# An LSTM and a GRU in 32 parallel stretches: sums of input products kept in memory, and the work moved to make room for it

## The chip, the cores and the metric

The kernel runs on all 8 cores of one Trainium2 chip, one program on every core. Two cores hold the two sequences of the batch, the other six run the same program on zeros. The metric is the device time in microseconds (us) of the slowest core.

## The reference

`x` has the shape (2, 2048, 512). An LSTM of width 512 runs over the 2048 steps and its output is added to `x`; a GRU of width 512 runs over that sum, with its own output added again.

```python
# LSTM, per step; c starts at 0, h at cond_1024
a = x_t @ Wx + b + h @ Wh               # 4 gates of 512 columns: i f o g
c = sigmoid(f) * c + sigmoid(i) * tanh(g)
h = sigmoid(o) * tanh(c)
# GRU, per step, on x + (the LSTM's output); h starts at 0
z = sigmoid([x_t, h] @ Wz + bz);  r = sigmoid([x_t, h] @ Wr + br)
cand = tanh([x_t, r * h] @ Wh + bh)
y_t = (1 - z) * h + z * cand
h = tanh(y_t @ Wp + bp) if t % 4 == 3 and t < T - 1 else y_t
```

## The kernel before

**Stretches.** The sequence is cut into 32 stretches (`SEGS`) of 64 steps (`L`), and all 32 are stepped at once, as the columns of the moving operand. A stretch starts from a state that isn't known, so each layer first runs a warm-up: the LSTM 40 steps (`LSTM_WARM`) on the end of the stretch before, the GRU 24 steps (`GRU_WARM`), which here are the first 24 positions of its own stretch, done again at the end as steps 64 to 87. The same inputs thus go through the same input weights twice: LSTM steps 0 to 39 use the positions of steps 64 to 103 of the stretch before, and GRU steps 64 to 87 those of steps 0 to 23.

**Precision.** Weights and states are split into two f16 parts, high and low. A `product` is one gate of one layer: 16 tiles of 128x128 weights, each as a high and a low part, each multiplied with a moving operand of 64 columns (32 high, 32 low). That makes 32 matmuls; a rough product (`parts` 1: LSTM steps below `LSTM_ROUGH` = 20, GRU steps below `GRU_ROUGH` = 8) leaves the low part of the weights out and has 16. A gate's bank in PSUM holds three slots for each row tile: high sum, low sum, bias. VectorE adds the three (`total`, L842), and ScalarE applies tanh (L510).

**The stages and TensorE's written order.**
1. Loading and scales: VectorE takes the largest of each weight piece (`piece_largest`, L775), ScalarE makes its high part (`high`, L506, 128x2048), VectorE its low part (`low`, L819), for the 8 LSTM pieces.
2. LSTM warm-up, steps 0 to 39: `lstm_h_products(i)`, `lstm_x_products(i + 1)`. VectorE also prepares the 7 GRU pieces here, behind the state of each step: maxima in steps 20 to 26, scales in step 27, low parts in steps 28 to 34 (`gru_weights`).
3. Joint stage, j = 0 to 63, LSTM step i = 40 + j beside GRU step q = j - 1:

```python
gru_rz(q)                   # R and Z products with the state
lstm_h_products(i)
gru_c(q)
if j + 1 < L: lstm_x_products(i + 1)
if gru_prop(q): gru_p(q)    # every fourth step
for g in (R_, Z_, C_): gru_x_products(g, j)
```

4. The tail, GRU steps 63 to 87 alone: `gru_rz(q)`, x product of C, `gru_c(q)`, x product of R for q + 1, `gru_p(q)` every fourth step, x product of Z for q + 1.

**POOL** (GpSimd) works in written order too: in the warm-up only `split_x(i + 1)` in step i (L625 and L627: the two parts of the LSTM's next input); in the joint stage `make_x1(j)` (L644: input plus LSTM state, which is the GRU's input), `split_x1(j)`, `make_keep` (L654), and the output (L659, L663).

Of the kernel before, what the change touches and what calls it, by code (L numbers as in the profile page):

```python
# [5 lines left out]
P = 128  # L6
# [15 lines left out]
GRU_ROUGH = 8  # L22
# [3 lines left out]
COLS = N * SEGS  # L26
HALVES = (slice(0, N // 2), slice(N // 2, N))
# [18 lines left out]
MAX_STEPS = range(LSTM_ROUGH, LSTM_ROUGH + PIECES - LSTM_PIECES)  # L46
SCALE_STEP = MAX_STEPS.stop
SPLIT_STEPS = range(SCALE_STEP + 1, SCALE_STEP + 1 + PIECES - LSTM_PIECES)

# [5 lines left out]
def segments_kernel(nc, x, h0, weights, biases, x1_store, out):  # L55
# [10 lines left out]
    with ExitStack() as ctx:  # L66
# [3 lines left out]
        def sem(name):  # L70
# [27 lines left out]
        h_half = sb("h_half", [P, N, SEGS])  # L98
# [24 lines left out]
        piece_max = sb("piece_max", [P, PIECES])  # L123
# [7 lines left out]
        weight_scale = sb("weight_scale", [P, 2])  # L131
# [15 lines left out]
        x_split, x_ready, x_used, h_high, h_ready = (sem(f"l_{n}") for n in ("x_split", "x_ready", "x_used", "h_high", "h_ready"))  # L147
        gate_mm, gate_sum, gate_tanh, uv_made, c_made, c_tanh, o_made, x1_made = (
            sem(f"l_{n}") for n in ("gate_mm", "gate_sum", "gate_tanh", "uv_made", "c_made", "c_tanh", "o_made", "x1_made"))
        x1_split, x1_ready, x1_used, g_high, g_ready, g_half = (  # L150
            sem(f"g_{n}") for n in ("x1_split", "x1_ready", "x1_used", "high", "ready", "half"))
# [6 lines left out]
        halves_ready, g_summed, out_made, out_stored = (sem(f"g_{n}") for n in ("halves_ready", "summed", "out_made", "out_stored"))  # L158
        near_made, near_mm, verdict = (sem(n) for n in ("all_near_made", "all_near_mm", "verdict"))
# [6 lines left out]
                 "r_tanh", "z_tanh", "cand_tanh", "p_tanh", "half_made", "rh_high", "rh_ready", "za_made", "keep_made",  # L166
# [22 lines left out]
        def fast_tiles(g, tiles, halved):  # L189
            return bank(fast_bank(g, tiles.start, halved))[:, tiles]  # L190
# [25 lines left out]
        def groups(main):  # L216
            return L // CHUNK if main else 0

# [33 lines left out]
        def _(sp):  # L252
# [5 lines left out]

            for k in range(L // CHUNK):
                q = GRU_WARM + k * CHUNK  # L260
                sp.wait_ge(out_made, (k + 1) * CHUNK)
                if k:
                    sp.wait_ge(out_stored, 16 * k)
                half = (k % 2) * CHUNK
                sp.dma_start(out[:, q % L * COLS:(q % L + CHUNK) * COLS],
                             y[:, half:half + CHUNK, :, :].rearrange("p t n s -> p (t n s)")).then_inc(out_stored, 16)
# [32 lines left out]
        def _(pe):  # L299
# [7 lines left out]
            def product(out_tile, bounds, piece, state, first, last, rough, ready=None, made=None):  # L307
                begins, ends = bounds
                parts = 1 if rough else 2
                for half in range(2):  # L310
                    if ready:
                        pe.wait_ge(ready[0], ready[1] + half)
                    for m in range(N):
                        for n in range(N)[HALVES[half]]:
                            for w in range(parts):
                                ins = mm(out_tile(m)[:, 0:2, :].rearrange("p k s -> p (k s)"),  # L316
                                         part(piece, w)[:, n * D + m * P:n * D + (m + 1) * P],
                                         state[:, n, :, :].rearrange("p k s -> p (k s)"),
# [12 lines left out]
            def lstm_x_products(i):  # L331
                pe.wait_ge(x_ready, i + 1)
                for k, g in enumerate(LSTM_ORDER):
# [4 lines left out]
                    ins = product(lambda m: bank(g)[:, m], ONE_BANK, lstm_x(g), x_parts[:, i % 2], True, False, i < LSTM_ROUGH)  # L338
                ins.then_inc(x_used, 1)

            def lstm_h_products(i):
                pe.wait_ge(h_ready, i + 1)
                for g in LSTM_ORDER:
                    if i == 0:
                        pe.wait_ge(low_made, lstm_h(g) + 1)
                    product(lambda m: bank(g)[:, m], ONE_BANK, lstm_h(g), h_parts, False, True, i < LSTM_ROUGH).then_inc(gate_mm, 1)

            def gru_product(g, q, piece, state, first, last, ready=None, made=None):
                halved = q >= HALVED
                return product(lambda m: bank(fast_bank(g, m, halved))[:, m], TWO_BANKS if halved and g != Z_ else ONE_BANK,  # L350
                               piece, state, first, last, q < GRU_ROUGH, ready, made)

            def gru_x_products(g, q):
                if g == R_:
                    pe.wait_ge(x1_ready, q + 1)
                if q == HALVED:
                    pe.wait_ge(halves_ready, 1)
# [3 lines left out]
                ins = gru_product(g, q, gru_x(g), x1_parts[:, q % 2], True, False)  # L361
                if g == C_:
                    ins.then_inc(x1_used, 1)
# [981 lines left out]
```

## Time and profile before

| | |
|---|---|
| Time of three runs | 1371.39 us median (1371.35 to 1371.8) |
| The profiled execution | 1372.89 us |
| Its span, slowest core (core 1) | 1371.2 us (the others 1364.7 to 1368.3) |
| Share of the span | TensorE 89%, VectorE 67%, ScalarE 28%, POOL 21% |
| Matmuls | 40868 |
| Chain that ended last | TensorE 77%, VectorE 14%, ScalarE 4% |

PE is TensorE's matmuls, PEld its weight loads, DVE VectorE, ACT ScalarE. In a row of a timeline the first number is the start in us from the span's start, the second the length; in square brackets stands for how long the engine had been idle before it and what ended that. Merged rows (x64) hold neighbours of one kind.

### The profile page before, as it was taken

The numbers are of one execution on the slowest core, as the hardware profiler recorded it, in microseconds if no ns is written. First come the engines' busy times: TensorE is split into PE (matmuls) and PEld (weight loads), VectorE is DVE, ScalarE is ACT, GpSimd is POOL, SyncE is SP. The second block draws the span as 40 slices with busy tenths as digits, with TensorE's granted clock in tenths as the row PEclk, the third lists the DMA queues.
The fourth block names the chain that finished last, engine by engine and source line by source line (L and its number), as shares of the span: only waits on it lengthen the run. The fifth ranks groups of instructions, "written<-read, shape, count | busy, mean of one in ns | idle before, by whom it ended". The sixth has DMA issues, their size and how long they took to land.

```text
span 1371.2 us, 87518 instructions; the slowest of 8 cores (1364.7 to 1371.2 us)
## 1 busy us (share of the span) xinstructions
PE 1217.6 (89%) x40868; PEld 1206.1 (88%) x40868; DVE 913.8 (67%) x2627; ACT 379.0 (28%) x964; POOL 294.0 (21%) x671
## 2 busy tenths in 40 slices
PE   0167799999999999999999999999999999787785
PEld 0157799999999999999999999999999999677775
DVE  4977778875876665656566565656565666566665
ACT  0333322442332222322222232322222222222222
POOL 0011100311222212111222222222222222222222
PEclk9999999999999999999999999999999999999998
DMA  9800000000000000000000000000000000000000
GB/s 280 302 2 4 3 5 4 5 5 5 5 5 4 5 5 5 5 5 5 5 12 12 4 13 12 4 12 5 12 12 5 12 12 4 11 11 11 18 12 13
DMA packets 5268, 29.82 MB, mean 22 GB/s; under 512 B 800, under 2 KB 800, under 8 KB 2848
## 3 DMA queue, kind: packets, MB, share of 16 engines
q1 hardware_dynamic: 4896, 24.14, 5.4%
q8 instruction: 322, 5.28, 1.6%
q14 instruction: 50, 0.41, 0.1%
HBM read 19.94 MB, written 4.19 MB: 18 GB/s over the span
## 4 chain that ended last, share of the span: by engine, by line
PE 77%; DVE 14%; ACT 4%; POOL 2%; issue 2%; DMA 1%; DVEq 0%; POOLq 0%; SPq 0%; ACTq 0%
PE ps L316 77%; DVE pre L842 3%; DVE g_pre L842 2%; ACT g_gates L510 2%; DVE arena L819 1%; DVE piece_max L775 1%; DMA xs<-in_x 1%; ACT gates L510 1%; POOL keep L654 1%; POOL x_parts L627 1%; DVE rh L924 1%; DVE rh_parts L929 1%; DVE largest L796 1%; ACT za L540 1%; DVE h_parts L895 1%
## 5 line engine op out<-in xcount | busy, mean ns | idle before, releaser
L316 PE MATMUL ps<-x_parts,arena 128*128 128x64 f16 x20096 | 625.1, 194 | 49.0 <-POOL x_parts L627 38.3
L316 PEld LDWEIGHTS ps<-x_parts,arena 128*128 128x128 f16 x20096 | 604.6, 98 | 55.4 <-POOL x_parts L627 41.1
L316 PE MATMUL ps<-h_parts,arena 128*128 128x64 f16 x12032 | 370.3, 193 | 31.4 <-DVE h_parts L895 22.3
L316 PEld LDWEIGHTS ps<-h_parts,arena 128*128 128x128 f16 x12032 | 359.4, 98 | 34.2 <-DVE h_parts L895 24.6
L842 DVE TENSOR_REDUCE g_pre<-ps 128x128 f32<-128x384 f32 (+1 forms) x340 | 161.8, 491 | 269.2 <-PE ps L316 269.2
L842 DVE TENSOR_REDUCE pre<-ps 128x128 f32<-128x384 f32 x416 | 225.4, 553 | 61.7 <-PE ps L316 60.5
L510 ACT ACTIVATE g_gates<-g_pre,back_half 128x128 f32<-128x128 f32 (+1 forms) x200 | 75.8, 389 | 520.9 <-DVE g_pre L842 520.9
L510 ACT ACTIVATE gates<-pre,back_half 128x128 f32<-128x128 f32 x312 | 125.3, 402 | 261.1 <-DVE pre L842 258.4
L316 PE MATMUL ps<-g_parts,arena 128*128 128x64 f16 x4704 | 152.7, 193 | 5.0 <-DVE g_parts L964 4.5
L316 PEld LDWEIGHTS ps<-g_parts,arena 128*128 128x128 f16 x4704 | 144.2, 98 | 5.7 <-issue 5.3
L625 POOL CAST x_parts<-xs 128x128 f16<-128x128 f32 (+1 forms) x192 | 57.9, 302 | 282.4 <-PE ps L316 245.0
L627 POOL TENSOR_TENSOR x_parts<-xs,x_parts 128x128 f16<-128x128 f32 (+1 forms) x192 | 94.3, 491 | 15.6
L644 POOL TENSOR_TENSOR xs<-h_lstm,xs 128x128 f32<-128x128 f32 x64 | 35.9, 560 | 279.3 <-DVE h_parts L893 279.3
L654 POOL TENSOR_TENSOR keep<-za,h 128x128 f32<-128x128 f32 x66 | 30.1, 455 | 303.5 <-ACT za L540 303.5
L316 PE MATMUL ps<-rh_parts,arena 128*128 128x64 f16 x2688 | 93.0, 193 | 1.4 <-DVE rh_parts L929 1.3
L316 PEld LDWEIGHTS ps<-rh_parts,arena 128*128 128x128 f16 x2688 | 84.5, 98 | 1.6 <-DVE rh_parts L929 1.4
L510 ACT ACTIVATE g_gates<-g_pre,back 128x128 f32<-128x128 f32 (+1 forms) x140 | 50.5, 379 | 106.6 <-DVE g_pre L842 106.6
L957 DVE TENSOR_TENSOR fresh<-zc,g_gates 128x128 f32<-128x128 f32 (+1 forms) x112 | 49.5, 449 | 5.9 <-ACT g_gates L510 5.9
L510 ACT ACTIVATE gates<-pre,back 128x128 f32<-128x128 f32 x104 | 41.8, 402 | 29.3 <-DVE pre L842 27.6
L305 PE MATMUL ps<-identity,spread 128*128 128x128 bf16 x3 | 0.8, 258 | 52.8 <-DVE spread L767 52.8
L316 PE MATMUL ps<-prop_parts,arena 128*128 128x64 f16 x1344 | 43.2, 193 | 4.9 <-DVE prop_parts L1004 2.7
L305 PEld LDWEIGHTS ps<-identity,spread 128*128 128x128 bf16 x3 | 0.3, 102 | 52.9 <-issue 28.8
(86 smaller groups left out, 787.9 us busy)
## 6 DMA issues: line engine op xcount, KB each, us to landing
arena<-in_weights SPq DMA_DIRECT2D x15, 1024.0 KB, 34.2
xs<-in_x SPq DMA_DIRECT2D x1, 4096.0 KB, 17.4
out<-y SPq DMA_DIRECT2D x16, 256.0 KB, 2.5
h_raw<-in_h SPq DMA_DIRECT2D x1, 2.0 KB, 1.7
bias_raw<-in_biases SPq DMA_DIRECT2D x1, 16.0 KB, 3.2
```

The source lines that it names most:

```text
L316: ins = mm(out_tile(m)[:, 0:2, :].rearrange("p k s -> p (k s)"), part(piece, w)[:, n * D + m * P:n * D + (m + 1) * P], state[:, n, :, :].r ...
L510: return nc.scalar.activation(dst, src, ACT.Tanh, scale=scale)
L540: nc.scalar.activation(za[:], g_gates[:, Z_], ACT.Copy, scale=-0.5, bias=0.5).then_inc(za_made, 1)
L625: g.tensor_copy(hi, src).then_inc(high, 1)
L627: g.tensor_tensor(lo, src, hi, ALU.subtract).then_inc(ready, 1)
L644: g.tensor_tensor(xs[:, j], h_lstm[:, (LSTM_WARM + j) % 2], xs[:, j], ALU.add).then_inc(x1_made, 1)
L654: g.tensor_tensor(keep[:], za[:], before, ALU.mult).then_inc(keep_made, 1)
L775: return v.tensor_reduce(out=piece_max[:, i:i + 1], in_=arena[:, i + SHIFT, :], axis=AX.X, op=ALU.max, apply_absolute_value=True)
L796: chain(v.tensor_reduce(out=largest[:, 0:1], in_=flat, axis=AX.X, op=ALU.max, apply_absolute_value=True))
L819: v.scalar_tensor_tensor(out=part(i, 1), in0=arena[:, i + SHIFT, :], scalar=weight_scale[:, layer:layer + 1], in1=part(i, 0), op0=ALU.mult ...
L842: v.tensor_reduce(out=dst, in_=tiles.rearrange("p m k s -> p m s k"), axis=AX.X, op=ALU.add).then_inc(done, by)
L957: v.tensor_tensor(fresh[:, tiles], zc[:, tiles], g_gates[:, C_, tiles], ALU.mult).then_inc(fresh_made, 1 if halved else 2)
```

## The change

- **LSTM inputs kept.** In warm-up steps 20 to 39 the x products stop short of the h products: VectorE adds bias, high and low sum of each gate into a fourth slot of the bank (`keep_x`, 4 sums behind the state of the step), the h products overwrite the two sums, and the gate's total takes the last three slots. ScalarE copies the fourth slot to an SBUF ring (`take`), SP stores it in DRAM. In LSTM steps 84 to 103 there are no x products and no `split_x`: the sums come back by DMA, and ScalarE copies them into the fourth slot (`lstm_put_back`, 4 copies behind the tanh of the cell).
- **GRU inputs kept.** In steps 0 to 23 VectorE sums the x products of the three gates to the ring (`keep_inputs`), ScalarE puts them back to the bank (`put_back`), SP stores them; steps 64 to 87 have neither x products nor `split_x1`, but the copies.
- **Rough GRU products.** `GRU_ROUGH` goes from 8 to 12, and `gru_product` is rough only where `q < GRU_ROUGH and not first`; the h products now pass `kept_input(q)` as `first`.
- **Weight preparation moved.** Maxima in halves of a piece, the GRU's in steps 0 to 13; scales in step 20; the high part in every second step from 21 to 33; the low part there on POOL, as two instructions of 128x2048.
- **Smaller.** `h_half` and its instruction go (a factor moves into one weight scale). The slots lie slot first, so the moving sums are written 32 + 32 columns apart. Warm-up inputs come from the stretch's own positions, and the state is shifted by one stretch at step 39.

```diff
-GRU_ROUGH = 8
+GRU_ROUGH = 12
+KEPT_RING = 4
-MAX_STEPS = range(LSTM_ROUGH, LSTM_ROUGH + PIECES - LSTM_PIECES)
-SCALE_STEP = MAX_STEPS.stop
-SPLIT_STEPS = range(SCALE_STEP + 1, SCALE_STEP + 1 + PIECES - LSTM_PIECES)
+MAX_STEPS = range(0, 2 * (PIECES - LSTM_PIECES))
+SCALE_STEP = LSTM_ROUGH
+SPLIT_STEPS = range(SCALE_STEP + 1, SCALE_STEP + 1 + 2 * (PIECES - LSTM_PIECES), 2)
...
+        def slots(b):
+
+            return ps[:, b, :].rearrange("p (k m s) -> p k m s", k=4, m=N)
...
+        FIRST_KEPT = L - LSTM_WARM + LSTM_ROUGH
+        def lstm_keeps(i):
+
+            return LSTM_ROUGH <= i < LSTM_WARM
+        def lstm_kept(i):
+
+            return i >= LSTM_WARM + FIRST_KEPT
+        def kept_input(q):
+
+            return q < GRU_WARM or q >= L
...
 # TensorE
+                    if lstm_keeps(i - 1):
+                        pe.wait_ge(x_taken, 4 * (i - 1 - LSTM_ROUGH) + k + 1)
...
+                    if lstm_keeps(i):
+                        pe.wait_ge(x_summed, 4 * (i - LSTM_ROUGH) + k + 1)
+                    if lstm_kept(i):
+                        pe.wait_ge(x_kept, 4 * (i - LSTM_WARM - FIRST_KEPT) + k + 1)
...
-                               piece, state, first, last, q < GRU_ROUGH, ready, made)
+                               piece, state, first, last, q < GRU_ROUGH and not first, ready, made)
...
-                gru_product(R_, q, gru_h(R_), state, False, True, ready, r_mm)
+                gru_input(R_, q)
+                gru_product(R_, q, gru_h(R_), state, kept_input(q), True, ready, r_mm)
...
-                if j + 1 < L:
+                if j + 1 < L and not lstm_kept(i + 1):
                     lstm_x_products(i + 1)
...
             for q in range(L - 1, GRU_STEPS):
                 gru_rz(q)
-                if q >= HALVED:
-                    gru_x_products(C_, q)
                 gru_c(q)
-                more = q + 1 < GRU_STEPS
-                if more:
-                    gru_x_products(R_, q + 1)
                 if gru_prop(q):
                     gru_p(q)
-                if more:
-                    gru_x_products(Z_, q + 1)
...
 # ScalarE
+            def take(i, k):
+
+                n = i - LSTM_ROUGH
+                if n >= KEPT_RING:
+                    act.wait_ge(x_stored, 16 * (n - KEPT_RING + 1))
+                act.wait_ge(gate_sum, 4 * i + k + 1)
+                nc.scalar.copy(kept[:, n % KEPT_RING, k], slots(LSTM_ORDER[k])[:, 3]).then_inc(x_taken, 1)
...
             for i in range(LSTM_WARM):
                 for k in range(4):
                     lstm_gate(i, k)
+                    if lstm_keeps(i) and k:
+                        take(i, k - 1)
                 lstm_cell(i)
+                if lstm_keeps(i):
+                    take(i, 3)
                 if i in SPLIT_STEPS:
                     high(LSTM_PIECES + SPLIT_STEPS.index(i))
...
 # POOL
+            def low(i):
+                raw = arena[:, i + SHIFT, :]
+                pool.wait_ge(high_made, i + 1)
+                g.tensor_scalar(raw, raw, scale_of(i), None, ALU.mult).then_inc(piece_scaled, 1)
+                pool.wait_ge(piece_scaled, i - LSTM_PIECES + 1)
+                g.tensor_tensor(part(i, 1), raw, part(i, 0), ALU.subtract).then_inc(low_made, 1)
...
             for i in range(LSTM_WARM):
                 split_x(i + 1)
+                if i in SPLIT_STEPS:
+                    low(LSTM_PIECES + SPLIT_STEPS.index(i))
...
 # VectorE
+            def keep_x(i):
+
+                for k, g in enumerate(LSTM_ORDER):
+                    dve.wait_ge(x_mm, 4 * i + k + 1)
+                    fast_total(slots(g)[:, 3], slots(g)[:, 0:3], x_summed)
...
+            def keep_inputs(q):
+                if q >= KEPT_RING:
+                    dve.wait_ge(kept_stored, 16 * (q - KEPT_RING + 1))
...
+                for g in (R_, Z_, C_):
+                    dve.wait_ge(x1_mm, 3 * q + 1 + g)
+                    fast_total(kept[:, q % KEPT_RING, g], fast_slots(0, g, WHOLE[0], False), kept_made)
```


## Rows read from the trace of the kernel before

**Rows 1.** By stretch: stretch, length, busy us (count) per engine, granted clock, DMA.
```profile
75.50:176.80 101.30, 78.70 (x2432) 74.31 (x2432) 76.51 (x210) 34.34 (x95) 15.58 (x38) 1.00 0.01 3
176.80:332.00 155.20, 155.15 (x5312) 155.16 (x5313) 116.88 (x266) 51.21 (x112) 22.07 (x40) 1.00 0.02 5
...
884.30:1153.20 268.90, 267.75 (x9124) 266.96 (x9121) 167.44 (x480) 70.62 (x185) 69.18 (x158) 1.00 0.03 9
...
1177.70:1362.00 184.30, 144.83 (x4736) 141.31 (x4736) 121.76 (x540) 49.52 (x154) 51.92 (x118) 0.99 0.03 11
```

**Rows 2.** A rough LSTM step in order of time: start, length, operation.
```profile
176.41 0.38 DVE L895 TENSOR_TENSOR h_parts<-h_lstm,h_parts 128x128 f16<-128x128 f32 x1
177.53 0.56 DVE L842 TENSOR_REDUCE pre<-ps 128x128 f32<-128x384 f32 x1 [0.73 <-PE ps L316]
```

**Rows 3.** Order of time in a full LSTM warm-up step.
```profile
188.83 2.28 DVE L775 TENSOR_REDUCE piece_max<-arena 128x1 f32<-128x2048 f32 x1
189.93 3.90 PE L316 MATMUL ps<-h_parts,arena 128*128 128x64 f16 x128
193.66 3.90 PE L316 MATMUL ps<-x_parts,arena 128*128 128x64 f16 x128
195.05 0.29 ACT L510 ACTIVATE tanh_c<-cell 128x128 f32<-128x128 f32 x1
```

**Rows 4.** Order of time around the second layer's scales, on VectorE.
```profile
241.10 0.15 DVE L781 TENSOR_REDUCE group_max<-piece_max 128x1 f32<-128x7 f32 x1
244.64 1.48 DVE L842 TENSOR_REDUCE pre<-ps 128x128 f32<-128x384 f32 x3
```

**Rows 5.** Groups on POOL and DVE by line: busy us, mean ns, idle.
```profile
L627 POOL TENSOR_TENSOR x_parts<-xs,x_parts 128x128 f16<-128x128 f32 x152 | 65.5, 431 | 12.4
L625 POOL CAST x_parts<-xs 128x128 f16<-128x128 f32 x152 | 45.5, 299 | 17.5 <-PE ps L316 13.4
L663 POOL TENSOR_SCALAR y<-y_sum,state_back 128x128 f32<-128x128 f32 x64 | 38.6, 603 | 6.3
L819 DVE SCALAR_TENSOR_TENSOR arena<-arena,weight_scale 128x2048 f16<-128x2048 f32 x15 | 35.2, 2382 | 7.3 <-ACT arena L506 7.3
```

**Rows 6.** Order of time where a GRU weight piece is split.
```profile
247.88 1.99 ACT L506 ACTIVATE arena<-arena,weight_scale 128x2048 f16<-128x2048 f32 x1
249.90 2.48 DVE L819 SCALAR_TENSOR_TENSOR arena<-arena,weight_scale 128x2048 f16<-128x2048 f32 x1 [0.90 <-ACT arena L506]
250.31 2.33 POOL L627 TENSOR_TENSOR x_parts<-xs,x_parts 128x124 f16<-128x124 f32 x1
```

**Rows 7.** TensorE, two joint steps with rough GRU products.
```profile
341.89 3.90 PE L316 MATMUL ps<-h_parts,arena 128*128 128x64 f16 x128
352.16 3.90 PE L316 MATMUL ps<-h_parts,arena 128*128 128x64 f16 x128
```

**Rows 8.** The last joint step, on core 0.
```profile
1151.54 3.90 PE L316 MATMUL ps<-h_parts,arena 128*128 128x64 f16 x128
1159.37 2.97 PE L316 MATMUL ps<-x_parts,arena 128*128 128x64 f16 x96 [3.00 <-POOL x_parts L627]
1159.57 0.29 DVE L964 TENSOR_TENSOR g_parts<-h,g_parts 128x128 f16<-128x128 f32 x1
```

**Rows 9.** The same products on core 1 and on core 7.
```profile
1161.29 5.30 PE L316 MATMUL ps<-x_parts,arena 128*128 128x64 f16 x96 [3.00 <-POOL x_parts L627]
...
1158.82 4.47 PE L316 MATMUL ps<-x_parts,arena 128*128 128x64 f16 x96 [3.00 <-POOL x_parts L627]
```

**Rows 10.** Order of time in one step of the GRU's tail.
```profile
1224.81 2.03 PE L316 MATMUL ps<-g_parts,arena 128*128 128x64 f16 x64
1228.52 0.34 DVE L949 TENSOR_SCALAR zc<-g_gates,half_scale 128x128 f32<-128x128 f32 x1 [0.47 <-ACT g_gates L510]
1230.58 0.21 DVE L964 TENSOR_TENSOR g_parts<-h,g_parts 128x64 f16<-128x64 f32 x1
1232.11 1.07 PE L316 MATMUL ps<-g_parts,arena 128*128 128x64 f16 x31
```

## What was predicted before the kernel ran

> **What bounds the kernel now.** I read the windows by stretch first. From 176.8 to 332.0 us (full LSTM warm-up) TensorE is busy all the time: 155.15 us for 5312 matmuls, 29.2 ns each. The late joint stretch is full too (267.75 of 268.9), but the rough warm-up (78.7 of 101.3) and the tail (144.8 of 184.3) are not [rows 1]. Only in the full stretches does a matmul taken out pay 29.2 ns; elsewhere a chain sets the step. So the timeline came next, one step of each stage: what ends last there, and what ends last once the removed work is gone.
>
> **The count.** LSTM steps 84 to 103 lose 4 x products of 32 matmuls: 2560, or 74.8 us at 29.2 ns. GRU steps 64 to 87 lose 3: 2304, or 67.3 us. On the other side, in `gru_product` a product is rough only if `not first`. The x products pass `True` as `first`, the h products now pass `kept_input(q)`, true for q below 24, and the P product passes `True`: no GRU product is rough any more, whatever `GRU_ROUGH` says. Steps 0 to 7 gain 96 matmuls each, and two P products 16.
>
> **Term A, start and rough warm-up: +4.8 us.** Maxima in halves: a half should take some 1.2 us of the 2.28 [rows 3]; 8 more instructions ahead of the first product, 0.5 us. In rough steps 0 to 13 VectorE's half now stands between `h_parts` (start 176.41) and the first gate's total (177.53), where it sat idle for 0.73 us [rows 2]; 1.2 us in there puts the total off by 0.31 us, and the rough step is a chain through VectorE: 14 x 0.31 = 4.3.
>
> **Term B, step 20: +2.5 us.** The scale chain holds VectorE from 241.10 to 244.64 [rows 4]. Before, it followed right behind the state; now four `keep_x` sums stand ahead of it, and TensorE's `max_spread`, which waits in order behind the x products, holds the h products. 2.0 us of sums plus 0.8 to the spread, against a start 0.3 us earlier than the x products' end.
>
> **Term C, the kept sums in steps 20 to 39: +2 us.** A full step is 7.46 us (189.93 to 197.39 would be 256 x 29.2 ns). The tanh of the cell starts 5.1 us into it, and the state is ready some 1.0 us before TensorE is free [rows 3]. `take` puts a copy ahead of that tanh (0.3 us), `keep_x` one sum (0.56) ahead of the h products: 0.9 of 1.0. No row has a ScalarE copy out of PSUM; from 0 to 0.5 us a step, I take 0.1: the cover is all but used up. The other sums and copies, the stores and the waits on them (one 256 KB store a step) lie beside TensorE's 7.46.
>
> **Term D, the low parts on POOL: +48 us.** Step i (21, 23, ... 33) has, in POOL's order, `split_x(i + 1)`, then the wait for ScalarE's high part, then two instructions over 128x2048, and only then `split_x(i + 2)`. Counting from the start of step i's h products: tanh of the cell 5.4, last `take` 6.05, high part 1.99 more [rows 6]: 8.1. TensorE wants `x_parts` of i + 2 at 7.47 + 3.73 = 11.2. What POOL needs for 128x2048 no row shows. Lower bound: the fused VectorE instruction, 2.38 us for both; upper: 16 times POOL's 128x128 rows, 0.431 and 0.603: 16.5 us [rows 5]. Between them: a second input (0.431 against 0.299 for the cast) costs 0.132 us per 128 elements, so 1920 elements more add 2.0 us per operand: 0.43 + 4.0 = 4.4 for the subtraction, 0.60 + 2.0 = 2.6 for the scaling, 7.0 together. Ready then at 8.1 + 7.0 + 0.2 + 0.85 (the split) = 16.15: TensorE stands for 4.95 us, 7 times: 34.7 us. With the bounds it is 0.3 or 14.4 us each. The second price is the clock after such a stand. The last joint step has one of 3.00 us; behind it the same 96 matmuls took 2.97 us on core 0 and 5.30 and 4.47 on cores 1 and 7 [rows 8, 9]; over all 8 cores (2.97 twice, 4.29 to 5.30 six times) the mean is 4.17, 1.2 us more, at the lower level of 1.2 GHz. Behind 4.95 us I take 1.9, between that mean and the 2.3 of core 1: 13.3 us.
>
> The Trainium skill (GPSIMD Engine Reference, Performance versus the Vector engine) gives 4497 ns for such a tensor_tensor of 2048 fp32 elements; with it in place of my 4.4 the term would be 48.7. Its page SBUF — State Buffer (Who interferes with whom) says that a VectorE instruction with two SBUF inputs and a GpSimd instruction that reads SBUF exclude each other; this trace agrees: `split_x` took 2.33 us beside VectorE's low part [rows 6]. Now POOL would be the one that holds VectorE's u, v and cell, until 15.3; that is behind the wait for `x_parts` anyway and would add nothing.
>
> **Term E, early joint stage: +21.5 us.** A step with rough GRU products lasts 10.27 us [rows 7], one with full ones 448 x 29.2 ns = 13.07: 8 x 2.8 = 22.4, two P products 0.9, less some 2.7 us of waits in steps with P that the longer step covers: 20.6. `keep_inputs` and `put_back` fit behind the GRU's state and beside the next R product, but in the six steps with P: 0.9.
>
> **Term F, late joint stage: +18 us instead of -75.** With `lstm_x_products` gone nothing covers the way from the h products over LSTM chain, `make_x1` and `split_x1` to the GRU's x products. The last joint step never had that cover: 7.83 us from the h products' start to these (1151.54 to 1159.37), TensorE idle for 3.00 of it [rows 8]. A step becomes 7.83 + 96 x 29.2 ns + 64 x 29.2 ns = 12.5 us. With P it waits for the GRU's state, which the four `lstm_put_back` copies delay a little (1159.57 + 0.29 on core 0 [rows 8], plus 0.2): 14.2. 15 x 12.5 + 5 x 14.2 = 258.7, against 268.9 for these 20 steps [rows 1]: -10.3. The same rows say what the stand costs in clock: 1.2 us a step, and with P, where TensorE is idle for 3.9 us, I take 2.1: +28.5.
>
> **Term G, tail: -8 us instead of -67.** A step starts its R product at 1224.81 and the next at 1232.11, 7.30 us. The state's first half is there at 1230.58 + 0.21 [rows 10]; without the x products the next step starts at 1230.9, 1.2 earlier. The C product could start earlier too, but its totals stand behind `zc` (1228.52) on VectorE. Steps with P gain 0.3. 6 x (3 x 1.2 + 0.3) = -23.4. `h_half` lies in VectorE's idle time. TensorE is then idle for 2.5 us in a step; the tail of before, with idle times up to 2.0, kept its clock (0.99) [rows 1]; 3.00 us lost it on six cores of eight. Between the two I let 0.55 of 24 steps pay 1.2: +16.
>
> Sum: 4.8 + 2.5 + 2 + 48 + 21.5 + 18 - 8 = +88.8 us on the profiled execution's 1372.9, which lies 1.5 above the median: 1460.
>
> **Rivals.**
> - *The clock holds in the thin stages.* All of 13.3 + 28.5 + 16 falls away: +31, 1402 us. For it: cores 0 and 4 kept it. Against: six of eight did not.
> - *POOL's low parts are all but hidden*, at VectorE's pace: D is 7 x 0.3 = 2, the sum +43, 1414 us. Against: at 128x128 POOL takes 1.5 times VectorE's time or more.
> - *POOL is as slow as 16 small instructions*: D is 7 x (14.4 + 1.9) = 114, 1526 us.
> - *Faster: the thin stages stay full.* If the way to the GRU's x products and the tail's chain left no wait, the removed matmuls would pay in full: 88.8 - 93 - 59 = -63, 1308 us. It decides from where F and G together give more than 79 us, the sum of the rest. Against: the 3.00 us wait stands in the row of the one step that has already lost its cover.
>
> **How the numbers follow.** Chances: forecast 0.62, clock holds 0.13, POOL hidden 0.11, POOL slower 0.05, faster 0.07, other 0.02. The first three lie between 1395 and 1500 with their own errors; that leaves out the slow POOL and the faster case. A measurement here tells 0.2% from no change. Faster 0.08, same 0.01, slower 0.91. The forecast's own range is 1435 to 1490.
>
> **What would show it.** 36804 matmuls and no pair of rough GRU steps at 10.27 us; seven waits of TensorE for `x_parts` of some 5 us between 230 and 340 us; late joint steps of 12.5 to 14 us with a wait on POOL in each; granted clock under 1.0 there and in the tail; tail steps of 6.1 us, or 7.3 where the clock is down. I'm wrong if POOL's 128x2048 instructions are short, if the clock stays up, or if the way to `x1_parts` is shorter without x products beside it.

## The result: 1487 us, and where the 8% went

The changed kernel takes 1487.42 us (median of 4 runs, 1485.71 to 1490.79) beside 1371.6 for the kernel before on the same chip: ratio 1.0843, 95% interval 1.0821 to 1.0866. The prediction said slower, 1460 us, range 1395 to 1500. It was 27 us too low, and over half of that is one term.

The profiled execution's slowest core (core 4) spans 1484.0 us, against 1371.2 on core 1 before: 112.8 us more, though TensorE does fewer matmuls. The page of the profile shows where: busy tenths of TensorE and GpSimd and the clock granted to TensorE, in 40 slices of 37 us.

```profile
PE 1188.6 (80%) x36804; PEld 1174.0 (79%) x36804; DVE 988.0 (67%) x2697; ACT 443.6 (30%) x1316; POOL 322.3 (22%) x597
...
PE   0177777767999999999999999987777878666665
...
POOL 0011134453011211121122222212121121121121
PEclk9999999888999999999999999998888888777776
```

The clock is down in two places: slices 8 to 10, among those in which POOL is busiest, and from slice 28 on, where the stored sums stand in for products. The windows by stretch say the same in numbers (length, busy us and count of PE, PEld, DVE, ACT, POOL, then the granted clock). They are rough warm-up, full warm-up, early joint stage, late joint stage, tail; they answer to [rows 1].

```profile
76.20:187.70 111.50, 85.02 (x2625) 80.61 (x2626) 95.76 (x237) 36.15 (x100) 16.01 (x38) 1.00 0.01 3
187.70:402.60 214.90, 165.68 (x5125) 164.45 (x5123) 152.58 (x321) 61.76 (x187) 81.05 (x54) 0.89 0.08 28
402.60:980.90 578.30, 574.58 (x19557) 572.56 (x19553) 386.38 (x1051) 169.52 (x465) 123.17 (x291) 1.00 0.05 16
980.90:1271.50 290.60, 227.35 (x6568) 225.12 (x6564) 162.93 (x460) 84.43 (x265) 55.77 (x120) 0.85 0.09 25
1295.20:1484.00 188.80, 117.35 (x2497) 114.03 (x2497) 121.28 (x528) 68.54 (x271) 36.20 (x72) 0.72 0.10 31
```

The stage bounds in both traces are starts of LSTM h products, so the stretches add up to the span. They are read on the slowest core of each run (1 before, 4 after), and the cores differ by a few us in each stretch:

| term | stretch | before | after | difference | predicted |
|---|---|---|---|---|---|
| A | start to step 20 | 182.5 | 187.7 | +5.2 | +4.8 |
| B | steps 20 and 21 | 14.9 | 17.1 | +2.2 | +2.5 |
| C, D | steps 22 to 39 | 134.7 | 197.8 | +63.1 | +50 |
| E | joint steps 0 to 42 | 552.2 | 578.4 | +26.1 | +21.5 |
| F | joint steps 43 to 62 | 269.0 | 290.6 | +21.6 | +18 |
| G | the rest | 217.9 | 212.5 | -5.5 | -8 |
| sum | | | | +112.8 | +88.8 |

Row G depends on the core most: the rest took 213.6 to 217.9 us before (core 1 was the longest) and 212.3 to 212.5 after.

**Steps 21 to 33.** Around one low part, in order of time, engine by engine. GpSimd:

```profile
301.31 5.44 POOL L765 TENSOR_SCALAR arena<-arena,weight_scale 128x2048 f32<-128x2048 f32 x1 [12.71 <-ACT arena L589]
306.83 4.05 POOL L767 TENSOR_TENSOR arena<-arena 128x2048 f16<-128x2048 f32 x1
310.83 0.35 POOL L753 CAST x_parts<-xs 128x128 f16<-128x128 f32 x1
311.26 0.43 POOL L755 TENSOR_TENSOR x_parts<-xs,x_parts 128x128 f16<-128x128 f32 x1
```

TensorE and VectorE in the same stretch:

```profile
301.04 3.90 PE L395 MATMUL ps<-h_parts,arena 128*128 128x64 f16 x128
311.75 5.45 PE L395 MATMUL ps<-x_parts,arena 128*128 128x64 f16 x113 [6.81 <-POOL x_parts L755]
```
```profile
304.52 0.65 DVE L1008 SCALAR_TENSOR_TENSOR u<-gates 128x128 f32<-128x128 f32 x1
...
306.86 4.17 DVE L1040 TENSOR_TENSOR h_lstm<-o_scaled,tanh_c 128x128 f32<-128x128 f32 x1
```

(The view ends at 317 us and with it the second row of TensorE; the whole group has 128 matmuls and takes 5.88 us.) TensorE stands 6.81 us for `x_parts`, and so at each of the seven pieces (6.31 to 6.81); the x products behind it take 5.9 to 6.2 us in place of 3.90. A pair of steps is 23.9 us instead of 14.93. The last row is a trap for the next experiment: an h_lstm product of 0.29 us takes 4.17, and GpSimd's subtraction began 0.03 us before it. That is so at five of the seven pieces; at the other two, `o_scaled` is the instruction that begins there, and is held as long instead of 0.35 us:

```profile
234.75 4.05 POOL L767 TENSOR_TENSOR arena<-arena 128x2048 f16<-128x2048 f32 x1
...
234.80 4.08 DVE L1023 TENSOR_SCALAR o_scaled<-gates,half_scale 128x128 f32<-128x128 f32 x1 [0.27 <-ACT gates L593]
```

**Late joint stage.** Two steps on TensorE; the row of before with the same wait is the middle one of [rows 8]:

```profile
1159.21 1.10 PE L395 MATMUL ps<-rh_parts,arena 128*128 128x64 f16 x32
1163.31 4.21 PE L395 MATMUL ps<-x_parts,arena 128*128 128x64 f16 x96 [3.00 <-POOL x_parts L755]
1167.35 2.03 PE L395 MATMUL ps<-g_parts,arena 128*128 128x64 f16 x64
1169.22 3.90 PE L395 MATMUL ps<-h_parts,arena 128*128 128x64 f16 x128
1172.95 1.10 PE L395 MATMUL ps<-rh_parts,arena 128*128 128x64 f16 x32
1177.68 1.86 PE L395 MATMUL ps<-g_parts,arena 128*128 128x64 f16 x32 [3.64 <-DVE g_parts L1109]
```

Steps without P last 13.7 to 14.0 us, those with P 16.5. In the 15 steps without P TensorE waits 3.00 us for `x_parts`, and the x products behind take 4.2 to 4.5 us in place of 2.97. In the five with P it waits 3.64 us for the GRU's state instead, and pays more behind it: 32 matmuls take 1.86 us and the 96 of the x products 4.67.

**Tail.** One step, against 7.30 us in [rows 10]:

```profile
1401.54 1.11 PE L395 MATMUL ps<-rh_parts,arena 128*128 128x64 f16 x32
1405.02 3.55 PE L395 MATMUL ps<-g_parts,arena 128*128 128x64 f16 x64 [2.36 <-DVE g_parts L1109]
1408.40 0.78 PE L395 MATMUL ps<-rh_parts,arena 128*128 128x64 f16 x21
```

The step is 6.86 us, 0.45 shorter; 64 matmuls that took 2.03 us at full clock take 3.55.

### The profile page after: what moved, and what is told of

Same layout as the page of the kernel before. It is cut to its first block, busy times and chain, and to the rows that moved or that the text cites. A ratio compares the mean times of both kernels' runs of the same rounds, so it can differ in the third digit from the quotient of the medians.

```text
span 1484.0 us, 80246 instructions; the slowest of 8 cores (1477.3 to 1484.0 us)
## 1 busy us (share of the span) xinstructions
PE 1188.6 (80%) x36804; PEld 1174.0 (79%) x36804; DVE 988.0 (67%) x2697; ACT 443.6 (30%) x1316; POOL 322.3 (22%) x597
## 4 chain that ended last, share of the span: by engine, by line
PE 63%; DVE 17%; issue 7%; POOL 7%; ACT 5%; DMA 1%; DVEq 0%; SPq 0%; POOLq 0%; ACTq 0%
PE ps L395 63%; DVE pre L983 3%; POOL arena L765 3%; DVE g_pre L983 3%; DVE piece_max L908 2%; ACT g_gates L593 2%; POOL arena L767 2%; ACT gates L593 1%; DVE arena L959 1%; DMA xs<-in_x 1%; ACT arena L589 1%; DVE h L1105 1%; POOL x_parts L755 1%; DVE fresh L1102 1%; DVE v_ L1014 1%
## 5 line engine op out<-in xcount | busy, mean ns | idle before, releaser
L395 PE MATMUL ps<-x_parts,arena 128*128 128x64 f16 x15616 | 526.1, 199 | 110.6 <-POOL x_parts L755 94.7
L395 PEld LDWEIGHTS ps<-x_parts,arena 128*128 128x128 f16 x15616 | 511.6, 102 | 116.7 <-POOL x_parts L755 97.4
L395 PE MATMUL ps<-g_parts,arena 128*128 128x64 f16 x4928 | 191.7, 207 | 76.4 <-DVE g_parts L1109 76.2
L395 PEld LDWEIGHTS ps<-g_parts,arena 128*128 128x128 f16 x4928 | 182.5, 107 | 79.4 <-issue 79.3
L753 POOL CAST x_parts<-xs 128x128 f16<-128x128 f32 x148 | 46.1, 312 | 199.8 <-PE ps L395 162.1
L652 ACT COPY ps<-kept 128x128 f32<-128x128 f32 (+1 forms) x192 | 40.6, 235 | 114.6 <-DVE kept L983 114.6
L755 POOL TENSOR_TENSOR x_parts<-xs,x_parts 128x128 f16<-128x128 f32 x148 | 68.3, 461 | 12.0
L983 DVE TENSOR_REDUCE kept<-ps 128x128 f32<-128x384 f32 x72 | 39.2, 555 | 38.8 <-PE ps L395 38.8
L395 PEld LDWEIGHTS ps<-prop_parts,arena 128*128 128x128 f16 x1408 | 51.3, 106 | 12.7 <-issue 10.7
L983 DVE TENSOR_REDUCE ps<-ps 128x128 f32<-128x384 f32 x80 | 41.2, 558 | 29.5 <-PE ps L395 29.5
```

Of the source, the lines that this page charges most:

```text
L395: ins = mm(out_tile(m), part(piece, w)[:, n * D + m * P:n * D + (m + 1) * P], state[:, n, :, :], start=first and m in begins and n == w == ...
L652: nc.scalar.copy(fast_slot(3, g, tiles, halved), kept[:, n % KEPT_RING, g, tiles]).then_inc(done, of_each // len(pieces_of(g, halved)))
L753: g.tensor_copy(hi, src).then_inc(high, 1)
L755: g.tensor_tensor(lo, src, hi, ALU.subtract).then_inc(ready, 1)
L983: v.tensor_reduce(out=dst, in_=three.rearrange("p k m s -> p m s k"), axis=AX.X, op=ALU.add).then_inc(done, by)
```

## Experiments

All ratios are to the kernel before, run beside each on one chip; one hundredth of the ratio is 13.7 us. "Stretch" is a difference of h-product starts as in the table. Differences of trace stretches carry a few us of scatter from core to core (see the last section). In the diffs "..." stands for what is left out.

**1. Low parts back on VectorE.**

```diff
 # VectorE
             def gru_weights(i):
...
+                if i in SPLIT_STEPS:
+                    low(LSTM_PIECES + SPLIT_STEPS.index(i))
...
 # POOL
                 split_x(i + 1)
-                if i in SPLIT_STEPS:
-                    low(LSTM_PIECES + SPLIT_STEPS.index(i))
```

> The changed kernel with one part undone: the seven GRU low parts are made by VectorE again, in one fused instruction each (2.33 us in the trace of before), at the same steps 21, 23, ..., 33; GpSimd makes none. Theory (the low parts on GpSimd cost 63 us: TensorE waits 6.3 to 6.8 us for the split input behind them in seven steps, and the clock falls after it): steps 21 to 34 go back to about 7.46 us each, the seven waits for x_parts are gone, and the time falls by 55 to 65 us, to 1422-1432, ratio to the kernel before 1.037 to 1.044. Rival 1 (the stretch is slow because of the kept sums, which also lie in steps 20 to 39): it falls by less than 15 us, to 1472 or more. Rival 2 (VectorE has no room for 2.33 us beside the kept sums): it falls by 30 to 50 us, with waits for VectorE in the odd steps.

Measured: 1439.23 us, ratio 1.0455 (1.042 to 1.049), 0.039 or 53 us below the changed kernel. Steps 20 to 39: 162.3 us instead of 214.9 (before: 149.6), at full clock. So the low parts cost 52.6 us more on GpSimd than on VectorE. The expectation of 55 to 65 us was a little high, as the low part is not free beside the kept sums: the seven steps behind one (22, 24, ... 34) take 8.57 us, not 7.47. Rival 2's mechanism is there in small, 7 x 1.1 us; on VectorE the four sums (1.95 us) and the low part (2.46) now stand in a row before the first gate's total, so ScalarE's copy of the kept sums comes late, and TensorE's x products wait for that copy (up to 0.94 us; here 0.63):

```profile
219.64 1.95 DVE L976 TENSOR_REDUCE ps<-ps 128x128 f32<-128x384 f32 x4
221.50 2.46 DVE L950 SCALAR_TENSOR_TENSOR arena<-arena,weight_scale 128x2048 f16<-128x2048 f32 x1
223.88 1.47 DVE L976 TENSOR_REDUCE pre<-ps 128x128 f32<-128x384 f32 x3
```
```profile
225.62 3.89 PE L395 MATMUL ps<-x_parts,arena 128*128 128x64 f16 x128 [0.63 <-ACT kept L611]
```

**2. Low parts still on GpSimd, the input split a step further ahead.**

```diff
             split_x(0)
+            split_x(1)
             for i in range(LSTM_WARM):
-                split_x(i + 1)
+                if i + 2 <= LSTM_WARM:
+                    split_x(i + 2)
                 if i in SPLIT_STEPS:
```

> The changed kernel with one reorder: GpSimd splits the LSTM's input two steps ahead in the warm-up (x of step i+2 before the low part of step i), so the low part of 9.5 us no longer stands ahead of the split that the next x products need. The low parts stay on GpSimd. Theory A (the queue order makes the wait, nothing else does): the seven waits for x_parts are gone, the fourteen steps go to 7.5-8 us, and the time falls by 50 to 60 us, to 1427-1437. Theory B (GpSimd's two-input instruction of 4.05 us also holds VectorE, as the h_lstm product of 4.17 us beside it showed, and a step can't go on without VectorE): each of the seven pieces still costs 2 to 5 us, the time falls only by 25 to 45 us, to 1442-1462, and VectorE instructions of some 4 us stand beside each subtraction. I hold B the likelier.

Measured: 1465.51 us, ratio 1.0653 (1.0635 to 1.0671), 26 us below the changed kernel; steps 20 to 39 190.2 us at a granted clock of 0.94. All waits for `x_parts` are gone, and theory B holds: the steps from 22 on take 11.43 and 9.01 us in turn, 5.5 a pair above two full steps. VectorE and TensorE at the first piece (core 7):

```profile
210.11 0.45 DVE L1025 TENSOR_SCALAR o_scaled<-gates,half_scale 128x128 f32<-128x128 f32 x1 [0.27 <-ACT gates L593]
210.59 4.18 DVE L1042 TENSOR_TENSOR h_lstm<-o_scaled,tanh_c 128x128 f32<-128x128 f32 x1
214.69 0.37 DVE L1043 TENSOR_TENSOR h_parts<-o_scaled,tanh_c 128x128 f16<-128x128 f32 x1
```
```profile
208.59 3.90 PE L395 MATMUL ps<-x_parts,arena 128*128 128x64 f16 x128
216.20 5.41 PE L395 MATMUL ps<-h_parts,arena 128*128 128x64 f16 x128 [3.71 <-DVE ps L985]
```

The state comes 3.9 us late, TensorE stands 3.71 us, and pays 1.5 more through the clock. In the changed kernel this hold had been covered by the longer wait; take that away and it is next.

**3 and 4. One half of the low part at a time**, in the order of experiment 2. First the scaling alone, the subtraction left out:

```diff
-                g.tensor_scalar(raw, raw, scale_of(i), None, ALU.mult).then_inc(piece_scaled, 1)
-                pool.wait_ge(piece_scaled, i - LSTM_PIECES + 1)
-                g.tensor_tensor(part(i, 1), raw, part(i, 0), ALU.subtract).then_inc(low_made, 1)
+                g.tensor_scalar(part(i, 1), raw, scale_of(i), 2.0 ** -13, ALU.mult, ALU.mult).then_inc(low_made, 1)
```

> The kernel with the split a step ahead, and of GpSimd's two instructions per low part only the one with one tensor input: the scaled piece times 2^-13 is written as the low part, the subtraction is left out (the GRU's weights come out slightly other). With both instructions steps 20 to 39 took 190.2 us, 5.5 us a piece above what two steps need. Theory (the two-input subtraction holds VectorE, the scaling doesn't): the stretch falls to 150-155 us, no VectorE instruction of about 4 us is left in it. Rival (any large GpSimd instruction slows VectorE): it stays above 170 us and VectorE's instructions beside the scaling are drawn out.

Measured in a single run: 1438.23 us; steps 20 to 39 take 159.1 to 162.3 us over the cores, not the 150 to 155 expected. No instruction of VectorE is drawn out in it, and TensorE waits for no engine, but stops briefly ("issue", see the last section) in many of these steps. It does not show that a scaling holds nothing, as only reductions out of PSUM run beside it; in experiment 2, `u` beside the 5.44 us scaling took 0.65 us instead of 0.28. Then the subtraction alone, the scaling left out:

```diff
-                g.tensor_scalar(raw, raw, scale_of(i), None, ALU.mult).then_inc(piece_scaled, 1)
-                pool.wait_ge(piece_scaled, i - LSTM_PIECES + 1)
                 g.tensor_tensor(part(i, 1), raw, part(i, 0), ALU.subtract).then_inc(low_made, 1)
```

> The same with the other half: only the subtraction, of the unscaled piece (the GRU's low parts come out as almost the negative of the high ones), and no scaling. Theory (the subtraction alone holds VectorE): the stretch of steps 20 to 39 stays at 180 to 190 us, 4 to 5.5 us a piece above two full steps, with a VectorE instruction of some 4 us beside each subtraction. Rival: it falls below 165 us.

Measured in a single run: 1438.59 us; steps 20 to 39 161.6 us. This was a miss, and the more useful for it: the subtraction is as long as ever, but it holds next to nothing. Groups of GpSimd, of the changed kernel, the scaling alone and the subtraction alone:

```profile
L765 POOL TENSOR_SCALAR arena<-arena,weight_scale 128x2048 f32<-128x2048 f32 x7 | 38.1, 5440 | 93.2 <-ACT arena L589 93.2
L767 POOL TENSOR_TENSOR arena<-arena 128x2048 f16<-128x2048 f32 x7 | 28.4, 4054 | 0.6
```
```profile
L765 POOL TENSOR_SCALAR arena<-arena,weight_scale 128x2048 f16<-128x2048 f32 x7 | 13.8, 1972 | 53.0 <-ACT arena L589 53.0
```
```profile
L765 POOL TENSOR_TENSOR arena<-arena 128x2048 f16<-128x2048 f32 x7 | 28.6, 4083 | 51.8 <-ACT arena L589 51.8
```

Without the scaling ahead of it the subtraction starts right behind ScalarE's high part, at 235.75 us in this trace, and VectorE has reductions out of PSUM in that time. They keep their length; only u, which begins near its end, is drawn out, to 0.84 us at most:

```profile
237.02 0.56 DVE L983 TENSOR_REDUCE pre<-ps 128x128 f32<-128x384 f32 x1 [0.37 <-PE ps L395]
238.42 0.56 DVE L983 TENSOR_REDUCE pre<-ps 128x128 f32<-128x384 f32 x1 [0.85 <-PE ps L395]
239.36 0.56 DVE L983 TENSOR_REDUCE pre<-ps 128x128 f32<-128x384 f32 x1 [0.38 <-PE ps L395]
239.83 0.37 DVE L1008 SCALAR_TENSOR_TENSOR u<-gates 128x128 f32<-128x128 f32 x1
```

The longest `u`, at the first piece, ends 0.14 us behind the subtraction:

```profile
203.75 4.09 POOL L765 TENSOR_TENSOR arena<-arena 128x2048 f16<-128x2048 f32 x1 [8.79 <-ACT arena L589]
...
207.14 0.84 DVE L1008 SCALAR_TENSOR_TENSOR u<-gates 128x128 f32<-128x128 f32 x1
```

So what a GpSimd subtraction costs depends on what VectorE issues while it runs. With two SBUF operands (h_lstm), or one and a scale factor (`o_scaled`), VectorE waits to its end; with its operand in PSUM it doesn't. For a VectorE instruction with two SBUF inputs the Trainium skill (SBUF — State Buffer, Who interferes with whom) states this exclusion, and these rows agree: 4.18 us for h_lstm against 0.56 for the reductions. And the full variant was slow not by the subtraction's length but because the 5.44 us of scaling pushed it onto h_lstm. The scaling into fp16 took only 1.97 us; that row has another output type and place, and a second constant, so which of these makes the difference stays open.

**5. Matmuls that compute nothing, in the thin stages.** Their results are overwritten or never read.

```diff
+            def lstm_filler(i):
+                for k, g in enumerate(LSTM_ORDER[:3]):
+                    pe.wait_ge(x_kept, 4 * (i - LSTM_WARM - FIRST_KEPT) + k + 1)
+                    product(lambda m: slots(g)[:, 1:3, m, :], ONE_BANK, lstm_x(g), x_parts[:, 0], True, True, False)
+
+            def gru_filler():
+                for _ in range(2):
+                    product(lambda m: slots(1)[:, 1:3, m, :], ONE_BANK, gru_x(R_), x1_parts[:, 0], True, True, False)
...
                 if j + 1 < L and not lstm_kept(i + 1):
                     lstm_x_products(i + 1)
+                elif j + 1 < L:
+                    lstm_filler(i + 1)
...
+            pe.wait_ge(gate_sum, 4 * (LSTM_WARM + L))
             for q in range(L - 1, GRU_STEPS):
                 gru_rz(q)
                 gru_c(q)
+                gru_filler()
```

> The changed kernel with matmuls added that compute nothing: in 19 of the last 20 joint steps 96 matmuls (three products' worth) into the LSTM's banks where the x products used to stand, and in the 25 tail steps 64 matmuls into a bank that is free, after the candidate's product; both lie in stretches in which TensorE waits (3.0 us and 2.4 us a step). Their results are overwritten or never read. Theory (what makes the thinned stages slow is the clock, which falls because TensorE idles there every step): the granted clock of both stages goes back to 1.0, the late joint steps fall from 13.8 to about 12.6 us, the tail steps from 6.84 to about 6.2, and the time falls by 25 to 45 us, to 1442-1462. Rival (the steps are bound by the chain through VectorE, ScalarE and GpSimd, and the clock is only a sign of it): the clock comes back and the time falls by less than 8 us, to 1479 or more. Rival 2 (the added matmuls stand in the path themselves): it rises above 1492.

Measured: 1444.5 us, ratio 1.0499 (1.0482 to 1.0517), 47 us below the changed kernel, with some 3,400 matmuls more. Late joint stage 266.3 us (from 290.6), tail 170.5 (from 188.8):

```profile
985.90:1252.20 266.30, 251.32 (x8486) 248.83 (x8482) 163.04 (x460) 84.44 (x265) 55.91 (x120) 1.00 0.10 28
...
1275.00:1445.50 170.50, 134.46 (x4033) 129.97 (x4033) 116.88 (x529) 66.67 (x271) 36.26 (x72) 0.92 0.11 35
```

With TensorE kept busy the clock comes back and the stages get shorter, though nothing was taken out. The late steps without P came to 13.06 us, though, not 12.6: 0.75 us of wait for the copies into PSUM and 2.81 of fillers are 0.56 more than the 3.00 they fill. In the steps with P, of which this is one, they just fill the 3.64:

```profile
1162.54 1.10 PE L395 MATMUL ps<-rh_parts,arena 128*128 128x64 f16 x32
1164.39 2.97 PE L395 MATMUL ps<-x_parts,arena 128*128 128x64 f16 x96 [0.75 <-ACT ps L631]
1167.28 1.09 PE L395 MATMUL ps<-g_parts,arena 128*128 128x64 f16 x32
```

**6. The late products computed again** (the sums are still made and stored in steps 20 to 39, and brought back for the GRU only).

```diff
         def lstm_kept(i):
-            return i >= LSTM_WARM + FIRST_KEPT
+            return False
...
```

> The changed kernel with the LSTM's stored sums no longer brought back: the last 20 joint steps multiply the input again (128 matmuls a step more, no copies into PSUM, no transfers back); that the sums are made and stored in steps 20 to 39 stays. Theory (thinning that stage costs more through the clock than it saves): the stage goes from 290.6 back to 269-271 us at a granted clock of 1.0, and the time falls by 18 to 24 us although 2,560 matmuls are added; ratio to the kernel before 1.066 to 1.072. Rival (the stage is long because of the copies and the transfers): the same direction, so it is told apart by the run with fillers, which kept both and came to 266.3 us. Rival 2 (the products saved are worth something): the time rises.

Measured: 1471.33 us, ratio 1.067 (1.0619 to 1.072), 24 us below the changed kernel. The stage is full again, 272.8 us (267.3 to 272.8 over the cores) with 2,560 matmuls more:

```profile
982.40:1255.20 272.80, 269.76 (x9125) 267.86 (x9122) 163.24 (x460) 70.63 (x186) 68.72 (x158) 1.00 0.04 12
```

By this run alone the copies and transfers could have been the cause. Experiment 5 had them too and took 266.3 us, so the clock is left.

**7. Rough h and P products of the GRU.**

```diff
-                               piece, state, first, last, q < GRU_ROUGH and not first, ready, made)
+                               piece, state, first, last, q < GRU_ROUGH and rough, ready, made)
```

(`rough` is an argument that only the x products pass as False.)

> The changed kernel with one condition altered: the GRU's h and P products of its first 12 steps are made with the weights' high part only, the x products with both parts (in the changed kernel no GRU product leaves a part out). 12 steps lose 48 matmuls of 29 ns and three P products lose 16 each: 12 x 1.40 + 3 x 0.47 = 18 us. Theory (the joint stage is bound by TensorE while it is full): the time falls by 14 to 20 us, to 1467-1473. Rival (those steps have slack in TensorE, or the clock falls once they are thinner): less than 6 us.

Measured: 1472.34 us, ratio 1.07 (1.0682 to 1.0718), 20 us below. A step without P is 11.67 us instead of 13.07 for 12 steps: 1.40 each, as expected. TensorE is what bounds this stage.

**8. Everything mended, both layers' sums kept**: experiments 1 and 7, fillers of 64 matmuls in the late stage, of 64 behind each candidate product in the tail and of 32 more behind each P product.

> The changed kernel, both layers' sums kept, with all that the runs showed mended at once: low parts on VectorE, the GRU's h and P products rough for 12 steps, fillers in the tail (64 matmuls behind each candidate product, 32 behind each P product) and in the late joint stage, there 64 in place of 96 (96 ended 0.56 us later than the wait they fill). Against the kernel before: start and rough steps +5, step 20 and the one after +2.2, low parts beside kept sums +8 to +10, early joint stage +9, late joint stage -10 if its steps come to 12.5 us at full clock, tail and its approach -29. Sum -13 to -17 us, ratio 0.988 to 0.991. Rival (64 matmuls don't hold the clock in the late stage; its steps are 13.8 us): +12 to +16 above that, ratio 0.998 to 1.003. Rival 2 (the steps stay at 13.06 us whatever the filler, bound elsewhere): ratio 0.995 to 0.999.

Measured: 1361.09 us, ratio 0.9908 (0.9885 to 0.993), a little faster than before. Late stage 259.0 us, its steps 12.51 and 14.07, at full clock:

```profile
914.30:1173.30 259.00, 236.13 (x7846) 231.16 (x7843) 163.06 (x460) 84.47 (x265) 55.83 (x120) 1.00 0.10 29
```

**9. The GRU's sums alone**, weights prepared in the steps where the kernel before does it, with rough h and P products for 12 steps. With the tail's fillers of experiment 8 and without:

```diff
         def lstm_keeps(i):
-            return LSTM_ROUGH <= i < LSTM_WARM
+            return False
...
-MAX_STEPS = range(0, 2 * (PIECES - LSTM_PIECES))
-SCALE_STEP = LSTM_ROUGH
-SPLIT_STEPS = range(SCALE_STEP + 1, SCALE_STEP + 1 + 2 * (PIECES - LSTM_PIECES), 2)
+MAX_STEPS = range(LSTM_ROUGH, LSTM_ROUGH + PIECES - LSTM_PIECES)
+SCALE_STEP = MAX_STEPS.stop
+SPLIT_STEPS = range(SCALE_STEP + 1, SCALE_STEP + 1 + PIECES - LSTM_PIECES)
...
```

> A version built from what the runs show: no LSTM sums are kept at all; the weights are prepared as in the kernel before (maxima in steps 20 to 26, low parts on VectorE from step 28); the GRU's sums are kept, its h and P products are rough for 12 steps; in the tail 64 matmuls that compute nothing follow each candidate product and 32 each P product. Against the kernel before: start and warm-up 0; early joint stage +8 to +10 (26.1 less 18 measured); late joint stage 0; tail -22 to -26 (170.5 us measured with fillers, 193.5 before). Sum -12 to -18 us, 1354 to 1360 on the chip of the first runs, ratio 0.986 to 0.992. Rival (the fillers' clock isn't held without the late stage's own, or the kept sums cost more than was seen): 0.995 to 1.005.

> The version with the GRU's sums alone kept, without its fillers. Theory (the tail's saving is mostly given back by the clock unless TensorE is kept busy): the tail goes from 165 us back to 188-190 us at a granted clock of 0.72, and the ratio to the kernel before from 0.988 to 1.003-1.008. Rival (the fillers mattered only because the late stage ahead had run at a lower clock): the tail stays below 175 us, ratio below 0.997.

> The version with the GRU's sums alone kept and with fillers in the tail, the same kernel as the run of that name, in more rounds and beside the two others: ratio 0.984 to 0.992 again.

Measured: with fillers 1361.38 us, ratio 0.988 (0.9833 to 0.9926), and again 1357.55, 0.9885 (0.9866 to 0.9904); without 1381.16, 1.0057 (1.0036 to 1.0078). Windows of the tail, without and with:

```profile
1189.70:1377.70 188.00, 115.54 (x2476) 112.25 (x2473) 121.23 (x528) 68.44 (x271) 36.34 (x72) 0.73 0.10 31
```
```profile
1189.80:1354.80 165.00, 131.66 (x4219) 126.60 (x4215) 115.05 (x528) 66.19 (x271) 36.48 (x72) 0.98 0.12 36
```

1,700 useless matmuls take 23 us off the tail, and the late stage ahead (full in both) has no part in it. Experiment 8, on the same chip as the second of these, kept the LSTM's sums as well and took 1361.09 us against 1357.55: keeping the LSTM's sums does not pay even with the late stage at full clock. What it saves there, some 10 us, is less than what it costs before (the joint stage starts at 347.1 us instead of 332.3).

**10. The control: the kernel before with 12 rough GRU steps.**

```diff
-GRU_ROUGH = 8
+GRU_ROUGH = 12
```

> The kernel before with one number altered, GRU_ROUGH from 8 to 12: no sums are kept, and x, h and P products of the GRU's steps 8 to 11 leave the weights' low part out too. It is the control for the version that beat both kernels, which also has 12 rough steps. In before a rough joint step takes 10.27 us and a full one 13.07: 4 x 2.8 = 11.2 us less and one P product's 0.5, so the time falls by 11 to 12.5 us, ratio 0.991 to 0.992. If so, of the 1.15% by which the version with kept sums and fillers is faster, most lies in the four rough steps. Rival (the rough steps thin the stage enough to lower the clock, or x products can't be rough without loss of time elsewhere): ratio above 0.996.

Measured: 1367.16 us, ratio 0.9944 (0.9922 to 0.9965). Steps 9 to 11 are 10.27 us as expected, and step 8, with P, 12.10, but the time falls by 8 us, not 11: the joint steps behind show more of the short stops described at the end. About half of experiment 9's 1.15% is this number alone; keeping the GRU's sums with fillers is worth the other half, 0.6% (net of its full x products in steps 0 to 11, which the tail reads again). Experiment 8, with both layers' sums, is 0.4% below this control, and the intervals overlap.

## Why the prediction was right in direction and 27 us low

- **A (right).** The start came to +0.7 us against 0.5, the half maxima to 1.21 us, the rough steps to 5.58 against 5.27: 0.31 each, 14 times, as worked out.
- **B (right).** 1.75 us in step 20 and 0.42 in the next, against 2.5; the table's +2.2.
- **C (too big by itself, and tied to D).** Steps 35 to 39 are 7.47 us; ScalarE's copy out of PSUM takes 0.25 us and is hidden. The cover is used up all the same, as experiment 1 shows: a low part of 2.46 us on VectorE in such a step costs 1.1.
- **D (the step that failed, by its size).** Mechanism, place and count were right: seven stands for `x_parts`. The mis-sized term is GpSimd's work for 128x2048. The subtraction, put at 4.4 us, took 4.05; the scaling, put at 2.6 us from a small row and one operand's slope, took 5.44. So 9.5 in place of 7.0: the split input is ready 18.2 us after the start of step i's h products (293.57 to 311.75) instead of 16.15 (the longer work alone would make it 18.6, but the scaling starts some 0.4 us sooner than put). The wait is 6.8 in place of 4.95, the clock 2.1 in place of 1.9. 63 us instead of 48, over half of the whole miss. The prediction's remark that GpSimd's hold on VectorE adds nothing was right only behind the wait: experiment 2 took the wait away and paid 5.5 us a piece.
- **E (right, 4.6 low).** That `not first` ends all rough GRU products is borne out by the count of 36804 and the steps of 13.07 us; experiment 7 gets 1.40 a step back. Too small was the charge for P steps: 14.5 us instead of 14.06 in the first 24 steps, 0.45 each rather than 0.15, and the steps of 12.0 to 13.6 before had given less slack than assumed.
- **F (right, 3.6 low).** 12.5 us a step at full clock, measured 12.51 in experiment 8; with P 14.2, measured 14.07; saving -10.3, measured -10.0 (259.0 against 269.0). The clock's price, +28.5, was 31.6: 290.6 less 259.0. The 1.2 us for a step without P was a mean over eight cores of one step, two of which had paid nothing; in the changed kernel every late step of the profiled core pays, 1.3 on average. A step with P, whose price was put at 2.1, pays 2.5.
- **G (right sign, for partly wrong reasons).** The steps at full clock would be 5.9 us, not 6.1: with fillers everything from the start of the last h products on takes 188.5 us against 217.9, -29.4 where -23.4 was written. Some 3 us of this are core 1's, which was the longest there before; against the middle of the eight (214.9) it is -26.4. The clock takes back 24.0, not 16: the prediction let a share of the steps pay, and all do (2.36 us of idle time in each, clock 0.72). That -23.4 and 16 came out as -8 is a rounding slip of 0.6 us.
- **Rivals.** "The clock holds" and "POOL hidden" are refuted by the clock column and the 6.8 us waits. The faster case needed the thin stages to stay full with the products gone; they don't. Experiment 8 fills them by force, and keeping both layers' sums is then 0.4% better than the control of experiment 10, within the intervals of the two; keeping the GRU's alone gives 0.6%.

## What to carry to other kernels

Work removed from TensorE pays only where TensorE is the bound. Where a chain sets the step, the removed matmuls turn into idle time, and the clock takes its price. Here it took 31.6 us against 10.0 gained in the late joint stage (idle times of 3.0 to 3.6 us in each step), and 24.0 against 29.4 gained in the tail (2.4 us). Price both, and try fillers shorter than the wait. Before moving work to GpSimd, look at what stands behind it in its queue, and at what VectorE does at that moment; a price for a large GpSimd instruction is not scaled up from small rows of another form.

## What the runs showed of the hardware

- GpSimd, 128x2048 fp32 in place times a scalar from SBUF: 5.44 us, longer than the subtraction of a piece's high part from it, into fp16 (4.05). Scaled into fp16: 1.97 us.
- A GpSimd subtraction of 4.05 us holds a VectorE instruction with two SBUF operands to its end (4.17 us instead of 0.29), and one with a tensor and a scale factor too (4.08 instead of 0.35); it leaves VectorE's reductions out of PSUM at 0.56. Beside the 5.44 us scaling `u` took 0.65 instead of 0.28.
- TensorE is at the lower clock level for a part of each step that repeats an idle time of 2.36 us (tail, 0.72 granted on average) or of 3.00 us (late joint stage, 0.85), and nearly always at full clock with 0.46 and 0.49 us of idle time in a tail step (0.98).
- TensorE shows stops of 0.2 to 1.0 us put down to "issue" in many joint steps, and in steps 20 to 39 of experiments 1, 3 and 4, at places that differ from core to core and run to run; two cores of the same run differ by up to 8 us in the early joint stage for it (575.5 and 583.2 in experiment 1). That is why trace stretches there are read to a few us only. Their cause was not tried and stays open.
